# A selective scan on VectorE: every step as one product and one sum over 512 columns

## Chip, cores and metric

The kernel runs on 1 core of a Trainium2 chip. The metric is the device time of one execution in microseconds (us): for the kernel before, the median of three runs, and one further execution that was profiled.

## What is computed

A Mamba layer and a feed-forward layer with a layer norm behind each, on x of shape (8, 1024, 256), all in float32. The part that matters here is the selective scan. With 512 channels (i) and 16 states (n), for each batch row and for each of 1024 time steps in order:

```python
dA  = jnp.exp(dt[..., None] * A)
dBu = (dt * u)[..., None] * Bm[:, :, None, :]

def step(h, inp):
    dA_t, dBu_t = inp
    h = dA_t * h + dBu_t
    return (h, h)

y = jnp.einsum('lbin,bln->bli', h_seq, Cm)
```

Around it stand an input projection, a causal convolution of four taps with a silu, the projections that give dt, B and C with their root-mean-square norms, a gate, an output projection, a residual and a layer norm. The feed-forward layer multiplies by W1, adds a sine of the hidden values, takes a relu, multiplies by W2, and has its own residual and layer norm.

## The kernel before, in words

**Tiles and steps.** The 1024 time steps are cut into 64 tiles of 16 steps, for all 8 batch rows at once. The state h of one step lies on 128 partitions (8 batch rows x 16 states) and 512 columns (the channels). Within a tile the steps t = 0 to 15 run in order, since each needs the state before it.

**One step of the scan (scan_step, L759 to L775), on VectorE.** The product (L769) multiplies the state of step t-1, which lies in the PSUM bank X[(t-1) % 2], by the decay dA of step t, and writes ah in SBUF. The sum (L774) takes the spread input that TensorE has put into X[t % 2], multiplies it by the per-partition scalar bs and adds ah; the result is the state of step t, in the same bank. Between product and sum stands mid(j, t) and behind the sum post(j, t): VectorE work for other parts of the pipeline, tied to certain steps. In a steady tile mid has work at t = 2, 4, 5, 6, 7, 14 and 15, and post at t = 1 to 6, 10, 13, 14 and 15. Steps 0, 8, 9, 11 and 12 have none.

**Halves.** The tuple WHOLE (L42) holds the steps that run over all 512 columns at once. The others run the product as two instructions of 256 columns each, then the sum as two. Each instruction waits by a semaphore for what it needs: a product for the sum of the step before (s_h, L768), a sum for its product (s_ah, L773) and for the spread input (s_xb, L771). A whole instruction adds 2 to its semaphore, a half adds 1, so that the counts of a step are the same in both forms.

**What VectorE works with.** TensorE spreads the input of step t+1 into X[(t+1) % 2] with one matmul (spread_x, L339 to L343). It waits there until the whole product of step t is done (L341), as that product reads the bank. TensorE's program is one list in order of t: ahead of and between the spreads stand the exponents for the decays (L335), the C products (L351), the projections (L359 and others), the feed-forward matmuls (L359, L367) and transposes, for tiles at other stages of the pipeline. At t = 9 it runs the spread for step 10 and then a part of L359, L461 and exponents; at t = 10 the spread for step 11, the C products of L351 and a part of L359; at t = 11 the spread for step 12. ScalarE computes the decays for two steps at a time, several steps ahead (L537, L543); their buffer holds 12 steps. GpSimd does the convolution, the reduction of the sine argument and the splits of numbers into bf16 parts.

**Stages.** For each j from -8 to 68 one round of 16 steps runs: tile j is scanned, tiles up to j + 7 are loaded and projected, and tiles down to j - 5 are gated, normed, put through the feed-forward layer and stored. Every engine has its program written out in this order; nothing is planned at run time. The last tiles (from j = 57 on) have no new projections behind them, and the last two have no new norms either, so that there VectorE's steps 2, 3 and 6 have nothing between product and sum.

Of the kernel before, what the change touches and what calls it, by code (L numbers as in the profile page):

```python
# [8 lines left out]
TS = P // B  # L9
# [29 lines left out]
TINY = 1e-19  # L39
TURNS = 0.1 * INV_2PI  # L40

WHOLE = (2, 3, 4, 5, 6, 7, 14, 15)  # L42
CONVS = 4
SPLITS = 3
SP_CAP = 80.0
# [63 lines left out]
def mamba_ffn_kernel(nc, x, w_in, w_x, w_dt, w_out, w1, w2, params, b2, consts, out):  # L109
# [12 lines left out]
    with ctx:  # L122
# [567 lines left out]
        def _(dve):  # L690
# [68 lines left out]
            def scan_step(j, t, between):  # L759


                halves = [slice(0, I)] if t in WHOLE else [slice(0, I // 2), slice(I // 2, I)]
                n = 2 // len(halves)
# [287 lines left out]
```

## Time and profile before

| what | value |
|---|---|
| median of three runs | 2060.73 us (2059.64 to 2064.22) |
| profiled execution | 2065.24 us |
| its span, first to last instruction | 2063.5 us |
| mean granted TensorE clock | 0.979 of full speed |
| TensorE busy (matmul) | 1922.7 us, 93% |
| VectorE busy | 1866.2 us, 90% |
| ScalarE busy | 1816.9 us, 88% |
| GpSimd busy | 1742.2 us, 84% |

The span is the stretch of one profiled execution that the trace covers; the execution's own time has some 2 us around it, and lies 4.5 us above the median of the three runs. Busy time is the time in which an engine had at least one instruction under way, so two that overlap count once. The start of an instruction in the order of time says when it went, its duration how long it was under way; the next instruction on the same engine can start before that end. A number in brackets behind an instruction is the time that its engine sat idle before it, with what released it. Matmuls are pipelined, so TensorE's busy share is no measure of how near it is to its peak.

### The profile page before, as it was taken

To read this page: it belongs to the slowest core of one execution; us is meant where nothing else is said; L and a number is where in the kernel's file an instruction comes from. 1 tells how busy PE (TensorE), PEld (TensorE's weight loads), DVE (VectorE), ACT (ScalarE), POOL (GpSimd) and SP (SyncE) were. 2 spreads that over 40 slices of the span, in tenths; PEclk is the share of its full clock that TensorE was granted. 3 is DMA by queue.
4 is the path that set the end of the run, shared out by engine and by line. 5 is a ranking of instruction groups with operands and counts; after the bars stand their busy time and mean duration, and the time that the engine had idled before them with its cause. 6 is when DMAs were issued, how large, how long until landed. Compare 5 with 4: busy or idle time off the path is not lost.

```text
span 2063.5 us, 40327 instructions
## 1 busy us (share of the span) xinstructions
PE 1922.7 (93%) x11396; PEld 1229.6 (60%) x11396; DVE 1866.2 (90%) x4479; ACT 1816.9 (88%) x2705; POOL 1742.2 (84%) x2566
## 2 busy tenths in 40 slices
PE   0478999999999999999999999999999999999995
PEld 0434566666666666666666666666666666665554
DVE  3159999999999999999999999999999999999991
ACT  1478899999999999999999999999999999999863
POOL 0564899999999999999999999999999999998645
PEclk9779999999999999999999999999999999999997
DMA  4143323332343233323332333233323332333300
GB/s 109 30 87 54 70 59 60 78 73 62 60 78 73 62 60 77 74 61 60 77 74 61 60 77 74 61 61 77 74 61 61 77 75 64 57 71 72 67 7 13
DMA packets 96300, 134.51 MB, mean 65 GB/s; under 512 B 16781, under 2 KB 92301, under 8 KB 92622
## 3 DMA queue, kind: packets, MB, share of 16 engines
q1 hardware_dynamic: 96078, 131.93, 33.0%
q8 instruction: 92, 1.51, 0.4%
q14 instruction: 130, 1.06, 0.2%
HBM read 71.59 MB, written 58.72 MB: 63 GB/s over the span
## 4 chain that ended last, share of the span: by engine, by line
PE 68%; DVE 16%; issue 8%; ACT 2%; POOL 1%; DMA 1%; DVEq 0%; SPq 0%; ACTq 0%; POOLq 0%
PE G L359 13%; PE X L342 9%; PE Y L351 9%; PE G L367 9%; PE E L335 8%; DVE X L774 7%; DVE ah L769 6%; PE G L373 4%; PE G L461 3%; PE G L425 2%; PE G L420 2%; PE G L427 2%; PE Y L447 2%; PE Y L388 2%; PE G L441 1%
## 5 line engine op out<-in xcount | busy, mean ns | idle before, releaser
L774 DVE SCALAR_TENSOR_TENSOR X<-X,bs,ah 128x256 f32<-128x256 f32 (+1 forms) x1536 | 834.1, 573 | 37.1 <-PE X L342 21.6
L769 DVE TENSOR_TENSOR ah<-X,dA 128x256 f32<-128x256 f32 (+1 forms) x1536 | 731.2, 503 | 20.7 <-ACT dA L543 3.3
L537 ACT ACTIVATE dA<-E 128x1024 f32<-128x1024 f32 x512 | 522.5, 1020 | 63.0 <-PE E L335 50.6
L543 ACT ACTIVATE dA<-dA 128x1024 f32<-128x1024 f32 x512 | 527.1, 1055 | 0.0
L342 PE MATMUL X<-rw,selX 96*128 96x512 bf16 x1024 | 392.9, 384 | 22.5 <-DVE ah L769 20.4
L995 POOL TENSOR_SCALAR cv<-hs,prm 128x128 f32<-128x128 f32 x1024 | 365.2, 379 | 32.2 <-ACT hs L679 31.1
L335 PE MATMUL E<-rw,selE 96*128 96x512 bf16 x1024 | 308.4, 382 | 5.5 <-DMA rw<-row_store 3.2
L342 PEld LDWEIGHTS X<-rw,selX 96*128 96x128 bf16 x1024 | 99.3, 97 | 301.9 <-DVE ah L769 158.5
L367 PE MATMUL G<-wf,kf 128*128 128x256 f32 x1024 | 262.9, 391 | 16.4 <-ACT kf L652 16.4
L351 PE MATMUL Y<-ah,cz 128*32 128x512 f32 x2048 | 273.3, 606 | 0.6 <-DVE v L825 0.4
L924 POOL TENSOR_SCALAR kf<-kf,amp,turn 128x128 f32<-128x128 f32 x512 | 222.1, 451 | 51.1 <-ACT kf L579 50.7
L359 PE MATMUL G<-x1T,wf 128*128 128x128 f32 x2048 | 260.0, 275 | 2.3 <-DVE r L792 1.2
L359 PEld LDWEIGHTS G<-x1T,wf 128*128 128x128 f32 x2048 | 254.8, 192 | 6.7 <-ACT x1T L597 2.0
L367 PEld LDWEIGHTS G<-wf,kf 128*128 128x128 f32 x1024 | 189.3, 195 | 39.4 <-ACT kf L652 17.4
L359 PEld LDWEIGHTS G<-xT,win 128*128 128x128 f32 x1024 | 135.2, 200 | 60.7 <-issue 49.2
L959 POOL TENSOR_SCALAR x<-r,rstd,shift 128x256 f32<-128x256 f32 x64 | 35.8, 559 | 142.3 <-DVE shift L860 142.3
L965 POOL TENSOR_TENSOR kr<-hid,kr 128x1024 f32<-128x1024 f32 x64 | 154.3, 2411 | 0.1
L930 POOL TENSOR_TENSOR kf<-kf,hid 128x1024 f32<-128x1024 f32 x64 | 152.4, 2382 | 0.4
L335 PEld LDWEIGHTS E<-rw,selE 96*128 96x128 bf16 x1024 | 100.5, 100 | 86.5 <-issue 24.5
L915 POOL TENSOR_TENSOR parts<-rest,parts 128x512 bf16<-128x512 f32 x128 | 149.1, 1165 | 0.3
L359 PE MATMUL G<-xT,win 128*128 128x128 f32 x1024 | 147.4, 290 | 1.9 <-ACT xT L664 1.9
L373 PE MATMUL G<-wo,vg 128*128 128x256 f32 x512 | 131.3, 378 | 0.0
(144 smaller groups left out, 3304.0 us busy)
## 6 DMA issues: line engine op xcount, KB each, us to landing
row_store<-parts SPq DMA_DIRECT2D x384, 128.0 KB, 2.4
rw<-row_store SPq DMA_DIRECT2D x192, 256.0 KB, 6.5
xn<-in_x SPq DMA_DIRECT2D x256, 32.0 KB
xk<-in_x SPq DMA_DIRECT2D x256, 32.0 KB
out<-ot SPq DMA_DIRECT2D x256, 32.0 KB
wf<-in_w SPq DMA_DIRECT2D x2, 1024.0 KB
rw<-a_parts SPq DMA_DIRECT2D x6, 256.0 KB, 9.6
win<-in_w_in SPq DMA_DIRECT2D x1, 1024.0 KB
```

The lines of the kernel that those rows point to most:

```text
L335: last = T.matmul(E[:, I * i:I * (i + 1)], selE[0:ROWS, :], rw[0:ROWS, j.slot(k, 2), strip(t + i), :], start=True, stop=True)
L342: T.matmul(X[t % 2][:, :], selX[0:ROWS, :], rw[0:ROWS, j.slot(k, 2), strip(t), :], start=True, stop=True).then_inc(s_xb, 1)
L351: last = T.matmul(Y[32 * g:32 * g + 32, :], columns[:, 32 * t:32 * (t + 1)], ah[:, t % ASTEPS, :], start=(h == 0), stop=(h == 3))
L359: last = T.matmul(outp[:, P * (m - m0):P * (m - m0 + 1)], w[:, k, col0 + P * m:col0 + P * (m + 1)], rhs[:, k, :], start=(k == 0), stop=(k ...
L367: last = T.matmul(G1[:, 0:H], kf[:, b, :], wf2[:, b, :], start=(b == 0), stop=(b == MF - 1))
L373: last = T.matmul(G2[:, 0:H], vg[:, m, :], wo[:, m, :], start=(m == 0), stop=(m == MI - 1))
L537: S.activation(pair(j, k, t), E[:, :], ACT.Exp).then_inc(s_p1, 1)
L543: S.activation(pair(j, k, t), pair(j, k, t), ACT.Exp, scale=-1.0).then_inc(s_da, 1)
L769: V.tensor_tensor(ah[:, t % ASTEPS, c], X[(t - 1) % 2][:, c], dA[:, step_slot(j, 0, t), c], MUL).then_inc(s_ah, n)
L774: V.scalar_tensor_tensor(X[t % 2][:, c], X[t % 2][:, c], bs[:, j.slot(0, RING), t:t + 1], ah[:, t % ASTEPS, c], MUL, ADD).then_inc(s_h, n)
L924: last = G.tensor_scalar(kf[:, m, :], kf[:, m, :], amp[:, m:m + 1], turn0[:, m:m + 1], MUL, ADD)
L995: last = G.tensor_scalar(cv[:, k, m, :], hs[:, m, c0 + B * k:c0 + B * k + P], prow("conv_w")[:, K * m + k:K * m + k + 1], 1.0, MUL, MUL)
```

## The change

Every one of the 16 steps of a tile runs whole; the halves are gone. The eight steps concerned are 0, 1 and 8 to 13.

```diff
-WHOLE = (2, 3, 4, 5, 6, 7, 14, 15)
+WHOLE = tuple(range(TS))
```

Nothing else is touched. The tuple is read in scan_step alone (L762), which then issues one product of 512 columns with an increment of 2 and one sum of 512 columns with an increment of 2 in each step.

## Rows read from the trace of the kernel before

In an order of time each line has the start in us from the start of the span, the duration in us, the engine, the line of the kernel, the operation, the tiles out<-in, the shapes and how many instructions the line merges.

**Rows 1.** Busy us, share of the span and instructions of each engine, whole span.

```profile
PE 1922.7 (93%) x11396; PEld 1229.6 (60%) x11396; DVE 1866.2 (90%) x4479; ACT 1816.9 (88%) x2705; POOL 1742.2 (84%) x2566
```

**Rows 2.** The chain that ended last, share of the span by engine.

```profile
PE 68%; DVE 16%; issue 8%; ACT 2%; POOL 1%; DMA 1%; DVEq 0%; SPq 0%; ACTq 0%; POOLq 0%
```

**Rows 3.** Order of time, VectorE: first product of tiles 4, 58, 59 (start us, us, what).

```profile
244.63 0.76 DVE L769 TENSOR_TENSOR ah<-X,dA 128x256 f32<-128x256 f32 x2
...
1834.64 0.75 DVE L769 TENSOR_TENSOR ah<-X,dA 128x256 f32<-128x256 f32 x2
...
1863.58 0.76 DVE L769 TENSOR_TENSOR ah<-X,dA 128x256 f32<-128x256 f32 x2
```

**Rows 4.** Order of time, VectorE, a steady tile: steps 9 to 13.

```profile
1028.28 0.75 DVE L769 TENSOR_TENSOR ah<-X,dA 128x256 f32<-128x256 f32 x2
...
1029.73 0.75 DVE L769 TENSOR_TENSOR ah<-X,dA 128x256 f32<-128x256 f32 x2
...
1031.77 0.74 DVE L769 TENSOR_TENSOR ah<-X,dA 128x256 f32<-128x256 f32 x2
...
1033.22 0.74 DVE L769 TENSOR_TENSOR ah<-X,dA 128x256 f32<-128x256 f32 x2
1034.22 0.88 DVE L774 SCALAR_TENSOR_TENSOR X<-X,bs,ah 128x256 f32<-128x256 f32 x2 [0.26 <-PE X L342]
1035.02 0.74 DVE L769 TENSOR_TENSOR ah<-X,dA 128x256 f32<-128x256 f32 x2
```

**Rows 5.** Order of time, VectorE, tile 59: products of steps 12, 13 and 14.

```profile
1885.92 0.74 DVE L769 TENSOR_TENSOR ah<-X,dA 128x256 f32<-128x256 f32 x2
...
1887.37 0.74 DVE L769 TENSOR_TENSOR ah<-X,dA 128x256 f32<-128x256 f32 x2
...
1889.04 0.69 DVE L769 TENSOR_TENSOR ah<-X,dA 128x512 f32<-128x512 f32 x1
```

**Rows 6.** Order of time, TensorE, the steady tile: spreads for steps 10 and 12.

```profile
1029.09 0.39 PE L342 MATMUL X<-rw,selX 96*128 96x512 bf16 x1 [0.16 <-DVE ah L769]
...
1033.80 0.38 PE L342 MATMUL X<-rw,selX 96*128 96x512 bf16 x1
```

**Rows 7.** VectorE by line and shape: busy us, mean ns | idle before, releasers.

```profile
L774 DVE SCALAR_TENSOR_TENSOR X<-X,bs,ah 128x256 f32<-128x256 f32 x1024 | 448.6, 483 | 17.6 <-PE X L342 16.8
L774 DVE SCALAR_TENSOR_TENSOR X<-X,bs,ah 128x512 f32<-128x512 f32 x512 | 385.5, 753 | 19.5 <-PE X L342 4.9 <-DVE ah L769 0.5 <-issue 0.3
L769 DVE TENSOR_TENSOR ah<-X,dA 128x256 f32<-128x256 f32 x1024 | 382.7, 415 | 13.1 <-ACT dA L543 2.9 <-DVE X L774 0.5
L769 DVE TENSOR_TENSOR ah<-X,dA 128x512 f32<-128x512 f32 x512 | 348.6, 681 | 7.7 <-DVE X L774 0.4 <-ACT dA L543 0.4 <-issue 0.3
```

**Rows 8.** Order of time, VectorE, a steady tile: step 3, and step 7 to 8.

```profile
1045.70 0.68 DVE L769 TENSOR_TENSOR ah<-X,dA 128x512 f32<-128x512 f32 x1
1046.51 0.76 DVE L774 SCALAR_TENSOR_TENSOR X<-X,bs,ah 128x512 f32<-128x512 f32 x1
1047.18 0.27 DVE L820 COPY dtT<-G 64x128 f32<-64x128 f32 x1
...
1053.53 0.68 DVE L769 TENSOR_TENSOR ah<-X,dA 128x512 f32<-128x512 f32 x1
...
1055.33 0.75 DVE L774 SCALAR_TENSOR_TENSOR X<-X,bs,ah 128x512 f32<-128x512 f32 x1
1056.20 0.76 DVE L769 TENSOR_TENSOR ah<-X,dA 128x256 f32<-128x256 f32 x2
```

**Rows 9.** Order of time, VectorE, the last tile: products of steps 1 to 4.

```profile
1981.12 0.74 DVE L769 TENSOR_TENSOR ah<-X,dA 128x256 f32<-128x256 f32 x2
...
1982.79 0.69 DVE L769 TENSOR_TENSOR ah<-X,dA 128x512 f32<-128x512 f32 x1
...
1984.51 0.69 DVE L769 TENSOR_TENSOR ah<-X,dA 128x512 f32<-128x512 f32 x1
...
1986.22 0.69 DVE L769 TENSOR_TENSOR ah<-X,dA 128x512 f32<-128x512 f32 x1
```

## The prediction

> **What bounds the kernel now.** I read the page's table of busy time first, then the chain that ended last, then VectorE's instructions grouped by shape, and last the order of time inside a steady tile. The busy table alone decides nothing: TensorE is busy for 93% of the span and VectorE for 90% [rows 1]. The chain gives TensorE 68% of the span and VectorE 16% [rows 2], so it passes between the two. What one tile waits for is read from the starts of VectorE's instructions.
>
> The first product of tile 4 starts at 244.63 us and that of tile 58 at 1834.64 [rows 3]: 54 tiles in 1590.0 us, **29.44 us a tile**. In tile 58, where TensorE has less to do because the projections for later tiles have ended, the same VectorE work takes 1863.58 - 1834.64 = 28.94 us [rows 3]. I take this as what VectorE needs when nothing holds it up. So in a steady tile it loses 0.50 us to others and runs its own chain the rest of the time.
>
> Where it loses them: at step 12 the sum starts after an idle time of 0.26 us put down to the spread matmul of L342; the step takes 1035.02 - 1033.22 = 1.80 us there [rows 4], against 1887.37 - 1885.92 = 1.45 in tile 59 [rows 5]. So 0.35 us are lost here, and 0.15 in places that I don't follow up. TensorE in turn waits for VectorE: the spread for step 10 starts at 1029.09 after 0.16 us of waiting for the product of step 9 [rows 6], which ends at 1028.28 + 0.75 = 1029.03 [rows 4]. From there TensorE works through other matmuls to the spread for step 12 at 1033.80 [rows 6]. So the cycle of a tile is: product of step 9, TensorE's stretch to the spread for step 12, the sum of step 12, and then VectorE alone for some 24 of 29.4 us. **VectorE's start-to-start times set the end**, not its busy time.
>
> **The change, step by step.** Eight of 16 steps (0, 1, 8 to 13) lose their cut into two halves of 256 columns; the other eight already run whole. Each changed step goes from four instructions to two, 1,024 fewer over the run. The semaphore counts stay (a whole instruction adds 2), so TensorE and ScalarE wait for the same points.
>
> By busy time this is a gain. The halves of 512 steps are busy for 382.7 + 448.6 = 831.3 us, the whole forms of the other 512 for 348.6 + 385.5 = 734.1 [rows 7]: 97 us less. But busy time is not what a step takes. In a halved step no instruction needs what the one just before it wrote: the first half of the sum needs the first half of the product, and meanwhile the second half of the product runs. The start-to-start time is 1029.73 - 1028.28 = 1.45 us at step 9 [rows 4].
>
> A whole step with nothing between its two instructions has no such cover, and the trace has it. In a steady tile step 3 has no instruction between product and sum: from 1045.70 to 1046.51 is 0.81 us, though the product lasts 0.68. From the sum of step 7 to the product of step 8 it is 1056.20 - 1055.33 = 0.87, though that sum lasts 0.75 [rows 8]. Each time the next instruction starts some 0.12 us after the end of the one that it needs. Where an unrelated instruction follows, it starts before that end: 1047.18 - 1046.51 = 0.67 after a sum, and 0.60 after a product, as the product of step 7 and two unrelated instructions of its size take 1055.33 - 1053.53 = 1.80 [rows 8]. So a dependent neighbour costs some 0.20 us each way. The last tile shows a whole step bare on both sides: step 2 takes 1984.51 - 1982.79 = 1.72 us and step 3 takes 1986.22 - 1984.51 = 1.71 [rows 9]. With 0.81 + 0.87 = 1.68 from the steady tile I take 1.70.
>
> Now the eight steps:
> - Steps 0, 8, 9, 11 and 12 have no other VectorE work: from 1.45 (without its wait, for step 12) to 1.70, **+0.25 each, +1.25**.
> - Step 1 is followed by the two-column shift of L860, which fits into the gap behind the sum: 1.70 against 1982.79 - 1981.12 = 1.67 now [rows 9], +0.03.
> - Step 10 is followed by a hidden half of L864, which fills the gap behind the sum: 0.81 + 0.67 + 0.60 = 2.08 against 1031.77 - 1029.73 = 2.04 [rows 4], +0.04.
> - Step 13 has two small instructions behind its sum, which fill that gap too. It takes 1889.04 - 1887.37 = 1.67 in tile 59 [rows 5]; I take +0.04 as at step 10.
>
> Together **+1.36 us a tile**, so VectorE's own chain becomes 28.94 + 1.36 = 30.30 us. The wait at step 12 should go. A whole product of step 9 ends 0.68 after its start, and the sum of step 12 can follow 1.70 + 2.08 + 1.70 + 0.81 - 0.68 = 5.61 us later. TensorE needs 1034.22 - 1029.03 = 5.19 from the end of that product to the start of that sum [rows 4, 6]. So TensorE turns from 0.35 us late to 0.42 early, and waits for products instead. What it has queued behind those waits (projections, transposes) comes later in the tile, but VectorE comes to read it later as well. ScalarE, busy for 88%, and GpSimd, for 84% [rows 1], have room to follow a longer tile.
>
> **The sum.** Tiles 4 to 57: 54 x (30.30 - 29.44) = +46. Tiles 58 to 63 run freely: 6 x 1.36 = +8. Tiles 0 to 3 wait for other things in part; I estimate +5 of their 4 x 1.36. That is +59 us. The profiled execution took 2065.24 us, 4.5 above the median of the three runs; it would become 2124, and the median 2060.73 becomes **2120 us**.
>
> Bounds of the costs: with 0.80 and 0.87, 1.67 for a bare step, the chain grows by some 1.15 to 30.09; 54 x 0.65 + 10 gives +45, 2106. With 1.72 throughout, some 1.50, and the unplaced 0.15 us kept, a tile takes 30.59; 54 x 1.15 + 15 gives +77, 2138. I take 1.70 as the middle of three values of the same shapes that lie within 0.04, and let the 0.15 go because a slower VectorE finds the other engines done.
>
> Against this stands a rule. In the rows an instruction that needs its predecessor's output starts 0.12 us after the predecessor's end, and one that doesn't starts 0.08 before it. The Trainium skill, page "VectorE: DVE Perf Modes", section "The DRAIN you can't avoid", says that after every operation the next one waits until the pipe is empty and that a semaphore costs nothing extra there; its section "The TRN2 errata — SBUF-src ops pay a fixed extra latency per instruction" asks for tiles of at least 512 elements, so that the fixed cost is paid once. By these the change would be a gain, as in the first rival; the starts in this trace do not agree with the first of them.
>
> **The rivals.** First, **faster: fewer instructions win.** If bare whole neighbours ran at the spacing of unrelated ones, 0.60 + 0.67 = 1.27 instead of 1.45, the chain would fall by 8 x 0.18 = 1.44 us and TensorE would set the pace, its 0.16 us of waiting [rows 6] gone: 54 x 0.16 = 9, and 6 x 1.44 = 9 in the freer last tiles, 2043 us. For it speaks the lower busy time; against it every bare pair in [rows 8, 9]. It decides if the 0.12 us belongs to something else that those few steps wait for. Chance 0.05.
>
> Second, **no change, 2061 us:** the extra time hides behind TensorE, which is busy for 93% [rows 1]. It would need 1.36 us of room on VectorE in each tile, and all the waiting that I find is 0.50. Chance 0.04.
>
> Third, **slower still:** the wait at step 12 stays, because the spreads for steps 10 and 11 go out later than I reckon and TensorE's fixed stretch follows them. It decides once TensorE loses over 0.42 us there. The price is 54 x 0.35 = +19, 2139 us. Chance 0.06.
>
> That the change doesn't act can be left out: the tuple alone picks the halves at L762.
>
> **How the numbers follow.** The forecast, 2106 to 2138, has 0.85. The range runs from 2104 to 2139, so that it takes in the third rival and leaves out the first two. About 0.2% is what a measurement of this kernel can tell from no change, some 4 us; faster 0.05, same 0.04 and slower 0.91 come from the cases above.
>
> **What would show it.** Right: VectorE's busy time falls by some 97 us while the span grows; bare steps take 1.68 to 1.72 us; a steady tile takes about 30.3; VectorE's waits for L342 nearly go and TensorE's waits for L769 grow. The step prices are wrong if bare steps take 1.45 or less; the reading of the bound is wrong if they take 1.70 and the tile still 29.4; the release at step 12 is wrong if its sum still waits for L342.

## The result and the profile after

The changed kernel takes 2133.06 us (median of four runs, 2130.47 to 2135.0), the kernel before 2060.62 beside it: a ratio of **1.0347 (95% interval 1.0329 to 1.0366), 3.5% slower**. The forecast was 2120, range 2104 to 2139. The profiled execution took 2131.36 us, 66.1 more than that of before; its span is 2129.6 us.

The page of the changed kernel: busy time of the engines, and the chain that ended last with its first shares.

```profile
PE 1947.6 (91%) x11396; PEld 1212.6 (57%) x11396; DVE 1839.9 (86%) x3455; ACT 1817.8 (85%) x2705; POOL 1736.8 (82%) x2566
...
DVE 54%; issue 25%; PE 7%; ACT 7%; DVEq 3%; POOL 1%; DMA 0%; SPq 0%; ACTq 0%; POOLq 0%
```

VectorE has 1,024 instructions fewer and is busy for 26 us less, and yet the chain has moved onto it: 54% against 16% [rows 2], and TensorE went from 68% to 7%. No engine is busier in share than before; the kernel waits inside VectorE's own order.

VectorE's scan lines, by line and shape (busy us, mean ns | idle before it, what ended that):

```profile
L774 DVE SCALAR_TENSOR_TENSOR X<-X,bs,ah 128x512 f32<-128x512 f32 x1024 | 774.5, 756 | 87.1 <-PE X L342 4.7 <-DVE ah L769 2.4 <-issue 0.5
L769 DVE TENSOR_TENSOR ah<-X,dA 128x512 f32<-128x512 f32 x1024 | 703.0, 687 | 64.5 <-issue 3.6 <-DVE X L774 1.9
```

Against [rows 7] the two lines are busy for 88 us less, 1477.5 against 1565.4. Their idle time went from 57.9 to 151.6 us, and hardly any of it has a releaser: some 130 of the 151.6 us lie in pieces of 0.08 to 0.15 us, mostly the time between the end of an instruction and the start of the one that needs it. Only 4.7 us are waits for TensorE's spread, against 21.7 before.

The order of time of VectorE in a steady tile, steps 9 to 13, which answers to [rows 4] and [rows 8]:

```profile
1056.07 0.69 DVE L769 TENSOR_TENSOR ah<-X,dA 128x512 f32<-128x512 f32 x1
1056.89 0.76 DVE L774 SCALAR_TENSOR_TENSOR X<-X,bs,ah 128x512 f32<-128x512 f32 x1
1057.78 0.69 DVE L769 TENSOR_TENSOR ah<-X,dA 128x512 f32<-128x512 f32 x1
1058.61 0.76 DVE L774 SCALAR_TENSOR_TENSOR X<-X,bs,ah 128x512 f32<-128x512 f32 x1
1059.27 0.68 DVE L864 TENSOR_TENSOR hid<-G,zb 128x512 f32<-128x512 f32 x1
1059.87 0.68 DVE L769 TENSOR_TENSOR ah<-X,dA 128x512 f32<-128x512 f32 x1
1060.68 0.76 DVE L774 SCALAR_TENSOR_TENSOR X<-X,bs,ah 128x512 f32<-128x512 f32 x1
1061.58 0.69 DVE L769 TENSOR_TENSOR ah<-X,dA 128x512 f32<-128x512 f32 x1
1062.40 0.76 DVE L774 SCALAR_TENSOR_TENSOR X<-X,bs,ah 128x512 f32<-128x512 f32 x1
1063.29 0.69 DVE L769 TENSOR_TENSOR ah<-X,dA 128x512 f32<-128x512 f32 x1
```

A bare step takes 1057.78 - 1056.07 = 1.71 us, product to sum 0.82 and sum to next product 0.89, where a halved one took 1.45. Step 10, with a hidden half behind its sum, takes 2.09. The sum of step 12 has no bracket any more, and its spread has been there for half a microsecond, as TensorE's spreads for steps 10 and 12 show:

```profile
1056.81 0.39 PE L342 MATMUL X<-rw,selX 96*128 96x512 bf16 x1 [0.37 <-DVE ah L769]
...
1061.53 0.38 PE L342 MATMUL X<-rw,selX 96*128 96x512 bf16 x1
```

The spread for step 10 now waits 0.37 us for its product, against 0.16 [rows 6], and the one for step 12 ends at 1061.91, 0.49 ahead of the sum. The first products of tiles 4 and 58 (order of time, VectorE) give the length of a tile:

```profile
244.49 0.69 DVE L769 TENSOR_TENSOR ah<-X,dA 128x512 f32<-128x512 f32 x1
...
1892.23 0.69 DVE L769 TENSOR_TENSOR ah<-X,dA 128x512 f32<-128x512 f32 x1
```

That is (1892.23 - 244.49) / 54 = **30.51 us a tile against 29.44** [rows 3], so 57.7 of the 66.1 us lie in tiles 4 to 57.

### The profile page after: what moved, and what is told of

Same layout as the page of the kernel before. It is cut to its first block, busy times and chain, and to the rows that moved or that the text cites. A ratio compares the mean times of both kernels' runs of the same rounds, so it can differ in the third digit from the quotient of the medians.

```text
span 2129.6 us, 39495 instructions
## 1 busy us (share of the span) xinstructions
PE 1947.6 (91%) x11396; PEld 1212.6 (57%) x11396; DVE 1839.9 (86%) x3455; ACT 1817.8 (85%) x2705; POOL 1736.8 (82%) x2566
## 3 DMA queue, kind: packets, MB, share of 16 engines
q8 instruction: 92, 1.51, 0.3%
## 4 chain that ended last, share of the span: by engine, by line
DVE 54%; issue 25%; PE 7%; ACT 7%; DVEq 3%; POOL 1%; DMA 0%; SPq 0%; ACTq 0%; POOLq 0%
DVE X L774 23%; DVE ah L769 22%; DVE xt L803 2%; PE G L367 1%; DVEq L773 1%; DVE hid L864 1%; ACT dA L543 1%; DVE var L870 1%; DVEq L768 1%; PE G L425 1%; PE E L335 1%; PE X L342 1%; PE G L420 1%; PE G L359 1%; ACT dA L537 1%
## 5 line engine op out<-in xcount | busy, mean ns | idle before, releaser
L774 DVE SCALAR_TENSOR_TENSOR X<-X,bs,ah 128x512 f32<-128x512 f32 x1024 | 774.5, 756 | 87.1 <-PE X L342 4.7
L769 DVE TENSOR_TENSOR ah<-X,dA 128x512 f32<-128x512 f32 x1024 | 703.0, 687 | 64.5 <-issue 3.6
```

Source lines behind the costliest of these rows:

```text
L769: V.tensor_tensor(ah[:, t % ASTEPS, c], X[(t - 1) % 2][:, c], dA[:, step_slot(j, 0, t), c], MUL).then_inc(s_ah, n)
L774: V.scalar_tensor_tensor(X[t % 2][:, c], X[t % 2][:, c], bs[:, j.slot(0, RING), t:t + 1], ah[:, t % ASTEPS, c], MUL, ADD).then_inc(s_h, n)
```

## The experiments

Each run's ratio is to the kernel before on the same chip; the changed kernel's is 1.0347. The edits of runs 1, 2, 10 and 11 are shown against the kernel before, that of run 5 against run 4, and those of runs 3, 4, 6 and 8 against the changed kernel; runs 7 and 9 make the edits of 6 and 8 in the kernel before. The step lengths called medians are taken over tiles 8 to 59.

**1. Only the bare steps whole.**

```diff
-WHOLE = (2, 3, 4, 5, 6, 7, 14, 15)
+WHOLE = (0, 2, 3, 4, 5, 6, 7, 8, 9, 11, 12, 14, 15)
```

> Only the five steps with no other VectorE work (0, 8, 9, 11, 12) become whole; steps 1, 10 and 13 keep their halves. Theory (dependent neighbours wait on VectorE, and VectorE's chain sets the pace): these five carry almost the whole loss, 0.26 us each of some 1.48 a tile, so the time is about 2123 us (2116 to 2130), a steady tile some 30.4 us. Rival (every whole step costs the same, wherever it stands): 5/8 of the 72 us, 2106 us.

Measured: 2119.31 us, ratio 1.0276 (1.0259 to 1.0293). It lies where the theory put it, 13 us from the rival's value: these five steps alone bring four fifths of the loss.

**2. Only the steps with work behind the sum whole.**

```diff
-WHOLE = (2, 3, 4, 5, 6, 7, 14, 15)
+WHOLE = (1, 2, 3, 4, 5, 6, 7, 10, 13, 14, 15)
```

> Only the three changed steps with other VectorE work behind the sum (1, 10, 13) become whole. Theory: their chain grows by 0.16 us a tile, which is less than what VectorE waits at step 12 anyway, so the time is 2058 to 2068 us. Rival (every whole step costs the same): 3/8 of the 72 us, 2088 us.

Measured: 2088.08 us, ratio 1.0126 (1.0111 to 1.0142). The theory's number missed, and the rival's was met to the microsecond. The order of time of VectorE, steps 9 and 10 of a steady tile, shows why:

```profile
1036.04 0.74 DVE L769 TENSOR_TENSOR ah<-X,dA 128x256 f32<-128x256 f32 x2
1036.71 0.87 DVE L774 SCALAR_TENSOR_TENSOR X<-X,bs,ah 128x256 f32<-128x256 f32 x2
1037.71 0.69 DVE L769 TENSOR_TENSOR ah<-X,dA 128x512 f32<-128x512 f32 x1
```

Step 9 is still halved and takes 1037.71 - 1036.04 = 1.67 us in place of 1.45. Its successor, now whole, needs both halves of the sum, and the second half is the instruction just before it: it starts 0.13 us after that half's end, 1036.71 + 0.87. So **the cost belongs to a dependent pair, not to a step**: a whole product right behind a halved sum pays it as well, here behind steps 0, 9 and 12, 3 x 0.22 us a tile. With them the chain is 28.94 + 0.66 + 0.16 = 29.76; the tiles of this run take 29.88. That the rival met the number is chance: by an equal price for each step, run 1 would have been 2106, and the losses of runs 1 and 2, 2.8% and 1.3%, add up to more than the 3.5% of both together, because these boundaries between forms vanish when all steps are whole.

**3. The dependence taken away.** Each sum adds the product of the step before, so that it needs nothing from the instruction in front of it. It is another recurrence with the same instructions.

```diff
-                    dve.wait_ge(s_ah, j.count(-1, 2 * TS, 2 * t + n * (i + 1)))
-                    V.scalar_tensor_tensor(X[t % 2][:, c], X[t % 2][:, c], bs[:, j.slot(0, RING), t:t + 1], ah[:, t % ASTEPS, c],
+                    early = 0 if j.static == 0 and t == 0 else 1
+                    dve.wait_ge(s_ah, j.count(-1, 2 * TS, 2 * (t - early) + n * (i + 1)))
+                    V.scalar_tensor_tensor(X[t % 2][:, c], X[t % 2][:, c], bs[:, j.slot(0, RING), t:t + 1], ah[:, (t - early) % ASTEPS, c],
```

> All steps whole, but each sum adds the product of the step before it, not its own, so it needs nothing from the instruction in front of it (the output is another recurrence; the work is the same). Theory: a bare sum starts some 0.60 us after its product in place of 0.82, VectorE's chain falls by 9 x 0.21 = 1.9 us to about 28.5 a tile, and TensorE and the cycle through step 12 set the pace: 2040 to 2065 us. Rival (whole instructions are 0.8 apart for another reason, such as the arrival of the spread input): 2133 us, unchanged.

Measured: 2039.14 us, ratio 0.9886 (0.9871 to 0.9901): 0.9 us below the theory's range of 2040 to 2065, and 94 us below the rival's unchanged 2133. Steps 0 and 1 of a steady tile (order of time, VectorE):

```profile
1025.80 0.69 DVE L769 TENSOR_TENSOR ah<-X,dA 128x512 f32<-128x512 f32 x1
1026.41 0.75 DVE L775 SCALAR_TENSOR_TENSOR X<-X,bs,ah 128x512 f32<-128x512 f32 x1
1027.30 0.69 DVE L769 TENSOR_TENSOR ah<-X,dA 128x512 f32<-128x512 f32 x1
```

The sum starts 0.61 us after its product, before that product's end; the product, which still needs the sum, starts 0.89 us after it. The same two instructions at the same size stand 0.82 apart in the changed kernel. So with the dependence the pair costs 0.21 us more. The sum still waits by a semaphore in run 3, but for a value that has been reached before. The Trainium skill, page "VectorE: DVE Perf Modes", section "The DRAIN you can't avoid", says of a chain of copies that a semaphore after each costs nothing extra, and that a next instruction that is not held back starts before the pipe is empty, which my prediction left out. The 0.61 us agrees with both; the 0.82 us of a sum whose wait is for the instruction just in front of it shows a cost, and the measurement decides.

A tile takes 29.19 us on average and 29.17 mostly, and TensorE is busy through all of a stretch of 29 us (busy time by engine, in that window):

```profile
1030.00:1059.00 29.00, 29.00 (x179) 18.85 (x178) 27.54 (x54) 27.55 (x42) 26.89 (x41) 1.00 0.35 68
```

The numbers behind the window's length are TensorE's matmuls and weight loads, VectorE, ScalarE and GpSimd, then the granted clock (1.00, the upper of its two levels), the DMA share and GB/s. From 300 to 1800 us TensorE is busy for 1499.6 of 1500 us. So I take 29.17 us as the length at which TensorE sets the pace; no run takes work off TensorE at this length.

**4. The gaps filled.** A tiny copy behind the product and one behind the sum of each bare step.

```diff
+BARE = (0, 8, 9, 11, 12)
...
+        fill = sb("fill", [P, 2 * TS, 2])
...
+                if t in BARE:
+                    V.tensor_copy(fill[:, 2 * t, :], one[:, :].to_broadcast([P, 2]))
                 between(j, t)
...
+                if t in BARE:
+                    V.tensor_copy(fill[:, 2 * t + 1, :], one[:, :].to_broadcast([P, 2]))
```

> All steps whole, and in the five bare steps one further tiny copy (128x2) behind the product and one behind the sum, ten more VectorE instructions a tile. Theory (the gaps are idle time): they fit into the gaps and the time stays at 2133 us within 5. Rival (the gap is a fixed cost of each instruction, or the engine is occupied in it): at least 0.09 us each as between L870 and L845, so 64 x 0.9 = 58 us more, 2190 us or above.

Measured: 2252.57 us, ratio 1.0925 (1.0908 to 1.0943). Far over, but not a clean test: the copies are not tiny where GpSimd is busy. Step 11 of a steady tile on VectorE, and GpSimd in that stretch (orders of time):

```profile
439.41 0.68 DVE L771 TENSOR_TENSOR ah<-X,dA 128x512 f32<-128x512 f32 x1
440.01 1.00 DVE L773 COPY fill<-one 128x2 f32<-128x2 f32 x1
440.93 0.75 DVE L778 SCALAR_TENSOR_TENSOR X<-X,bs,ah 128x512 f32<-128x512 f32 x1
441.59 1.02 DVE L781 COPY fill<-one 128x2 f32<-128x2 f32 x1
```

```profile
438.61 2.38 POOL L936 TENSOR_TENSOR kf<-kf,hid 128x1024 f32<-128x1024 f32 x1
440.94 0.63 POOL L915 TENSOR_SCALAR parts<-rest 128x512 bf16<-128x512 f32 x1
441.53 1.06 POOL L944 TENSOR_SCALAR kr<-hid 128x1024 f32<-128x1024 f32 x1
```

A copy of two columns lasts 1.00 us and ends at 441.01, with GpSimd's instruction of 438.61, which ends at 440.99. The second ends at 442.61 with GpSimd's of 441.53, at 442.59. (The long ones stand at steps 11 and 12, not at 8 and 9, as the expectation of the next run says.) In steady tiles step 11 takes 3.10 us and step 12 2.25 (medians) against 1.71 and 1.72 without copies, 1.92 us a tile, which is all of the loss. Steps 0, 8 and 9 hold copies too, most of 0.16 to 0.27 us, and take 1.72 as without them: there the copies fit into the gaps, as the theory had it.

**5. The gaps filled with reductions** in place of the copies.

```diff
-                    V.tensor_copy(fill[:, 2 * t, :], one[:, :].to_broadcast([P, 2]))
+                    V.tensor_reduce(fill[:, 2 * t, 0:1], prm[:, 0:2], AX.X, ADD)
...
-                    V.tensor_copy(fill[:, 2 * t + 1, :], one[:, :].to_broadcast([P, 2]))
+                    V.tensor_reduce(fill[:, 2 * t + 1, 0:1], prm[:, 0:2], AX.X, ADD)
```

> As the run with filled gaps, but the ten small instructions are reductions of two columns to one, as L845 and L851 are, in place of copies, which lasted up to 1 us at steps 8 and 9 while GpSimd was busy and 0.16 us elsewhere. Theory (the gaps are idle time): bare steps stay at 1.69 to 1.74 us and the time at 2133 us within 6. Rival (the engine is occupied in the gap): 58 us more or above, 2190.

Measured: 2128.21 us, ratio 1.0315 (1.0301 to 1.0329). Step 12 of a steady tile (order of time, VectorE):

```profile
1029.93 0.69 DVE L771 TENSOR_TENSOR ah<-X,dA 128x512 f32<-128x512 f32 x1
1030.54 0.15 DVE L773 TENSOR_REDUCE fill<-prm 128x1 f32<-128x2 f32 x1
1030.76 0.76 DVE L778 SCALAR_TENSOR_TENSOR X<-X,bs,ah 128x512 f32<-128x512 f32 x1
1031.42 0.15 DVE L781 TENSOR_REDUCE fill<-prm 128x1 f32<-128x2 f32 x1
1031.65 0.69 DVE L771 TENSOR_TENSOR ah<-X,dA 128x512 f32<-128x512 f32 x1
```

The step takes 1.72 us with four instructions as it does with two, the sum still 0.83 behind its product. The gap is idle time: 640 instructions more cost nothing.

**6. and 7. Real work moved into a gap**, the product xt of L803 from between product and sum of step 7 to behind the sum, first in the changed kernel, then in the kernel before.

```diff
             def mid(j, t):
...
-                if t == 7 and j.on(2):
-                    dve.wait_ge(s_uT, j.count(2))
-                    dve.wait_ge(s_cbm, j.count(-2))
-                    V.tensor_tensor(xt[:, j.slot(2, RING), :], G0[:, :], dtk[:, :], MUL).then_inc(s_x, 1)
...
             def post(j, t):
...
+                if t == 7 and j.on(2):
+                    dve.wait_ge(s_uT, j.count(2))
+                    dve.wait_ge(s_cbm, j.count(-2))
+                    V.tensor_tensor(xt[:, j.slot(2, RING), :], G0[:, :], dtk[:, :], MUL).then_inc(s_x, 1)
```

> All steps whole, and the product xt of L803 moves from between product and sum of step 7 to behind the sum, where a dependent pair has a gap of 0.2 us. The same instructions. Theory: step 7 goes from 2.68 to some 2.47 us, and as VectorE's chain sets the pace, 62 x 0.2 = 13 us come off: 2120 us (2115 to 2126). Rival (the pace is set elsewhere, or a gap costs the same wherever it is filled from): 2133 us.

> The kernel before (halves as they were), with the same move of xt behind the sum of step 7. Theory: VectorE's part of the cycle through step 12 falls by 0.2 us a tile, down to TensorE's floor of about 29.17 that the run without the dependence showed: some 13 us less, 2048 us (2043 to 2053). Rival (TensorE alone sets the pace of the kernel before): 2061 us, unchanged.

Measured: 2115.56 us in the changed kernel, ratio 1.0253 (1.0239 to 1.0267), and 2051.85 us in the kernel before, ratio 0.9944 (0.9932 to 0.9957). Both came as the theory had them, the first at the low end of its span. The first shows VectorE's order setting the pace of the changed kernel: the same instructions, one pair uncoupled, some 0.9% of the time. The second shows it for the kernel before, down to the floor of run 3: most of its tiles take 29.17 us, and TensorE is busy for 1499.6 of the 1500 us from 300 to 1800 there too. The move in that kernel, steps 7 and 8 (order of time, VectorE):

```profile
1046.70 0.74 DVE L774 SCALAR_TENSOR_TENSOR X<-X,bs,ah 128x512 f32<-128x512 f32 x1
1047.36 0.67 DVE L833 TENSOR_TENSOR xt<-G,dtk 128x512 f32<-128x512 f32 x1
1047.96 0.74 DVE L769 TENSOR_TENSOR ah<-X,dA 128x256 f32<-128x256 f32 x2
```

Behind the sum xt starts after 0.66 us and the next product 0.60 after xt; without xt there, that product came 0.87 after the sum [rows 8]. So xt, 0.60 wherever unrelated work surrounds it, costs 0.39 here.

**8. and 9. Less work for TensorE**, in the changed kernel and in the kernel before: the term u * D is left out.

```diff
-                    if t == 7 and j.on(0):
-                        for m in range(MI):
-                            T.matmul(Y[:, P * m:P * (m + 1)],
-                                     u[:, j.slot(0, RING), m, :], diagD[:, m, :], start=False, stop=False)
```

> All steps whole; TensorE leaves out the four matmuls of u with diag(D) at step 7 (the term u * D is missing), about 0.89 us of its work in each tile. Theory (VectorE's chain sets the pace, TensorE waits for it): 2133 us within 6. Rival (TensorE sets the pace still): 64 x 0.89 = 57 us less, 2076 us.

> The kernel before without the four matmuls of u with diag(D) at step 7 (the term u * D is missing). Theory (the cycle product of step 9, TensorE's stretch to the spread for step 12, sum of step 12, then VectorE alone; those matmuls stand outside the stretch): unchanged, 2063 us within 5. Rival (TensorE's whole list sets the pace of the kernel before): down to VectorE's free chain of some 28.95 a tile plus waits, 2035 to 2045 us.

Measured: 2132.56 us in the changed kernel, ratio 1.0335 (1.0319 to 1.0351); 2064.80 us against 2064.47 in the kernel before, ratio 1.0004 (0.9994 to 1.0013). In neither does it matter that TensorE has some 0.89 us a tile less to do. In the kernel before TensorE looks busy for 93% of the span and lies on 68% of its chain [rows 1, 2], and still its work at step 7 costs nothing. That its stretch between the spreads for steps 10 and 12 does cost time was read from rows; no run takes work out of that stretch.

**10. Every step in halves.**

```diff
-WHOLE = (2, 3, 4, 5, 6, 7, 14, 15)
+WHOLE = ()
```

> Every step in halves, the opposite of the change. Theory (a whole step is cheaper where other work stands beside it, a halved one where nothing does): steps 2, 4, 5, 6 and 14 become longer by some 0.17 to 0.2 us each, steps 3 and 7 change by less than 0.05, VectorE's chain grows by some 0.9 us a tile to 29.9, and the time is about 2098 us (2085 to 2112). Rival (halves are the better form wherever they stand): 2061 us or below.

Measured: 2076.10 us, ratio 1.0060 (1.0045 to 1.0075). Slower, as the theory had it, but by less, below its range. Of the steps with work on both sides four became longer about as reckoned (step 5 takes 2.11 us against 1.92, step 14 2.11 against 1.93, from start to start, medians), step 2 by 0.07 only. And the pairs at the boundaries went away: step 1 takes 1.51 against 1.67, step 15 1.63 against 1.72, step 7 2.65 against 2.68, which I had left out.

**11. The form chosen by the cover.**

```diff
-WHOLE = (2, 3, 4, 5, 6, 7, 14, 15)
+WHOLE = (4, 5, 6, 14)
```

> Whole only where other VectorE work stands both behind the product and behind the sum (steps 4, 5, 6, 14); halves at steps 2, 3, 7 and 15 as well, which the run with every step in halves showed to be shorter, or not longer together with the step before, in that form. Theory (the form should follow the cover, and a whole product right behind a halved sum pays too): VectorE's chain falls by some 0.24 us a tile, and the time goes down to TensorE's floor of 29.17 a tile, 2050 us (2045 to 2056). Rival (each halved step costs more instructions and so more time): 4 x 0.1 us a tile more, 2085 us or above.

Measured: 2047.34 us, ratio **0.9909 (0.9894 to 0.9924)**, 0.9% faster than the kernel before and within the theory's range. Four whole steps, chosen by their cover, are better than eight; none (run 10) and all 16 (the change) are worse than eight. A tile takes 29.27 us, close to the 29.17 of runs 3 and 7.

## Why the prediction was right

**The bound.** VectorE's start-to-start times set the end of both kernels: runs 8 and 9 (TensorE's work off, no effect) and 6 and 7 (one pair of VectorE uncoupled, a gain) show it. The cycle through step 12 fits both runs of the kernel before, 7 and 9; that TensorE's stretch closes it was argued from rows.

**The price of a bare step.** Forecast 1.70 us, measured 1.71 to 1.72. That the 0.12 us after an instruction's end belongs to the dependence was argued from rows; run 3 shows it for the pair product to sum, and run 5 that the engine has nothing to do in it. For the pair sum to product no run takes the dependence away; in run 7 an independent instruction in the product's place starts 0.66 us after the sum, where the product came after 0.87. What the 0.12 us is made of, no run separates.

**The other steps.** Step 10 took 2.09 (forecast 2.08), step 13 1065.01 - 1063.29 = 1.72 (1.71), step 1 1041.68 - 1039.97 = 1.71 (1.70); the starts that aren't shown above are these:

```profile
1039.97 0.69 DVE L769 TENSOR_TENSOR ah<-X,dA 128x512 f32<-128x512 f32 x1
...
1041.68 0.69 DVE L769 TENSOR_TENSOR ah<-X,dA 128x512 f32<-128x512 f32 x1
...
1065.01 0.69 DVE L769 TENSOR_TENSOR ah<-X,dA 128x512 f32<-128x512 f32 x1
```

But the sums hide a flaw in how I split them: by step, not by dependent pair. Run 2 shows that a whole step also lengthens a halved one in front of it. With all steps whole no such boundary is left, so the total came out the same; that is luck of this change, and for run 2 the same way of reckoning missed by 20 us.

**Step 12's wait** went, with TensorE 0.49 us early (forecast 0.42). The third rival, its return, did not come; nor did the first two.

**The size.** The median grew by 72 us, the forecast was 59. Against the profiled execution, the three terms of the sum came out as +57.7 for tiles 4 to 57 (forecast +46), +8.3 for the last six (+8) and 0 for the first four (+5). The last two are from the same starts: the last sum ends at 2007.24 us before and at 2073.17 after, the first product starts at 122.20 and 122.08. So **the mis-sized term is the steady tile**, 30.51 us in place of 30.30; the 5 us for the first four tiles, of which nothing came, hid part of that. Somewhat under half of the 0.21 is the step prices, each 0.01 to 0.02 us over mine: a typical tile takes 1061.58 - 1031.19 = 30.39 from its step 12 to the next. The other 0.12 is the step where I let the unplaced 0.15 us of the kernel before go, since a slower VectorE would find the other engines done. That failed in part: some tiles are still longer, mostly by late starts in VectorE's own order (below). The upper of the prediction's bounds, which keeps the 0.15 and takes 1.72 for a bare step, had a tile of 30.59 us and is the nearer one. The remaining 6 us, between 66 in the profiled executions and 72 in the medians, is scatter of single executions that I can't place.

**What missed.** The engine's busy time fell by 26 us, not by 97. I took the difference of the two forms' busy time for it; added up line by line, busy time fell by 88. But a half of the product overlaps the half of the sum behind it, and in the engine's total an overlap counts once: products and sums taken together were busy for 1502.6 us before and 1477.5 after, 25 us less. Whole instructions with gaps between them overlap nothing.

## What to carry to other kernels

Cut an instruction in two where it would stand right behind the one that it needs, and keep it whole where independent work stands between: the number of instructions and the busy time did not tell the time of this chain of dependent ones. Read the price from the starts of a pair that is already there, one with and one without something in between. Look at the boundary too: a whole instruction behind a halved one waits for the second half, and independent work of the same engine put into such a gap is partly free.

## What the runs showed that I had not expected

A copy of two columns on VectorE took 0.15 to 1.03 us in the filled steps of tiles 8 to 59, and up to 8.98 us in the others. Each of the 270 copies that lasted over 0.3 us ends within 0.05 us of the end of a GpSimd instruction. A reduction of two columns in the same places took 0.142 to 0.152 throughout. The duration of all copies behind products in run 4 and of all reductions there in run 5 (ns, minimum/median/maximum):

```profile
L773 DVE COPY fill<-one x320: 151/274/8983, 122.1 to 2188.0; 128x2 f32<-128x2 f32 x160
```

```profile
L773 DVE TENSOR_REDUCE fill<-prm x320: 142/146/147, 122.4 to 2064.3; 128x1 f32<-128x2 f32 x160
```

The Trainium skill, page "SBUF — State Buffer", section "Who interferes with whom", says that copies can take an SBUF port pair that VectorE shares with GpSimd, under a lock held for the whole instruction, and that reductions never do; the rows agree with it.

The changed kernel shows single late starts of VectorE, by some 0.35 us against the same step in other tiles, although what they wait for had ended 0.48 us before, in place of some 0.12:

```profile
1117.33 0.69 DVE L769 TENSOR_TENSOR ah<-X,dA 128x512 f32<-128x512 f32 x1 [0.48 <-DVE X L774]
...
1270.78 0.76 DVE L774 SCALAR_TENSOR_TENSOR X<-X,bs,ah 128x512 f32<-128x512 f32 x1 [0.48 <-PE X L342]
...
1424.12 0.69 DVE L769 TENSOR_TENSOR ah<-X,dA 128x512 f32<-128x512 f32 x1 [0.48 <-DVE X L774]
...
1577.53 0.76 DVE L774 SCALAR_TENSOR_TENSOR X<-X,bs,ah 128x512 f32<-128x512 f32 x1 [0.48 <-DVE ah L769]
```

These four are 153.3 to 153.5 us apart, at different places of a tile: the product of step 9, its sum, the product of step 10, its sum. The trace has more beside them: some 0.7 us after each of the four starts, a packet of 8 KB begins on DMA queue q14, of the kind that the profile calls instruction. And in run 8, with less work for TensorE, the late starts stand at the same instructions of the same tiles 32, 37, 42 and 47. That points to the loading of VectorE's program, not to another engine; no run tried it, and the cause stays open.
